# Eight-core graph attention layer: large loads in 2 KB packets, and the flag read ahead of the last store

**Trace summary.** How to read it: one execution, slowest core, us unless ns; L and a number is a source line. 1 busy time by engine, 2 the same in 40 slices (tenths; PEclk the granted TensorE clock), 3 DMA queues, 4 the chain that set the end, 5 groups by cost and what they waited for, 6 DMA issues and landing times.

```text
span 116.8 us, 1554 instructions; the slowest of 8 cores (112.6 to 116.8 us)
## 1 busy us (share of the span) xinstructions
PE 87.7 (75%) x412; PEld 63.3 (54%) x412; DVE 69.8 (60%) x217; ACT 52.4 (45%) x135; POOL 47.6 (41%) x69
## 2 busy tenths in 40 slices
PE   0619709997847866892858998999999998999400
PEld 0113105662525445480734776968898896899200
DVE  2034583686998179993788998786762554040420
ACT  3102410085314134940563545875868967437200
POOL 4001202056821725676209927757045703910400
PEclk9999999999999999999999999999999999999975
DMA  3999999999999721993011002000000000010020
GB/s 46 295 245 251 330 334 344 321 324 298 321 262 238 226 77 36 314 344 122 0 45 51 0 3 45 0 6 0 0 0 0 0 6 0 20 70 0 6 98 8
DMA packets 3713, 14.85 MB, mean 127 GB/s; under 512 B 626, under 2 KB 1650, under 8 KB 2420
## 3 DMA queue, kind: packets, MB, share of 16 engines
q1 hardware_dynamic: 2976, 13.11, 35.8%
q0 software_dynamic: 576, 1.57, 5.6%
q10 hardware_dynamic: 148, 0.02, 0.2%
HBM read 14.17 MB, written 0.52 MB: 126 GB/s over the span
## 4 chain that ended last, share of the span: by engine, by line
DMA 40%; PE 34%; DVE 8%; SPq 5%; issue 4%; ACT 2%; POOL 1%; DVEq 0%; POOLq 0%
DMA adjb<-in_adj 29%; PE ps L1081 12%; PE ps L1068 11%; DMA work<-in_x,raw 8%; PE ps L1014 3%; DMA work<-in_x,idx 3%; SPq L306 3%; PE ps L1051 2%; DVE raw L654 2%; PE ps L1007 1%; PE ps L986 1%; DVE st L791 1%; SPq L312 1%; PE ps L997 1%; POOL work L386 1%
## 5 line engine op out<-in xcount | busy, mean ns | idle before, releaser
L654 DVE FIND_INDEX8 raw<-ones,adjb 128x8 uint32<-128x2056 int32 x8 | 18.4, 2294 | 0.0
L500 ACT ACTIVATE work<-adjb 128x2048 uint8<-128x2048 int32 x8 | 15.3, 1916 | 0.1
L1068 PE MATMUL ps<-h1T,w 128*128 128x128 f32 x128 | 15.3, 276 | 0.0
L1068 PEld LDWEIGHTS ps<-h1T,w 128*128 128x128 f32 x128 | 15.1, 192 | 0.2
L386 POOL DMA_INDIRECT work<-in_x,raw x4 | 4.2, 1052 | 18.2 <-DVE raw L654 17.9
L528 ACT COPY work<-ps 128x256 f32<-128x256 f32 x12 | 4.5, 376 | 15.4 <-PE ps L986 15.3
L986 PE MATMUL ps<-ident,work 128*128 128x128 f32 x24 | 5.0, 290 | 8.1 <-DMA work<-in_x,raw 4.0
L943 PE MATMUL ps<-wqkv,xTs 128*128 128x512 f32 x16 | 9.4, 718 | 0.0
L986 PEld LDWEIGHTS ps<-ident,work 128*128 128x128 f32 x24 | 2.9, 147 | 11.9 <-DMA work<-in_x,raw 5.2
L386 POOL DMA_INDIRECT work<-in_x,near_idx x4 | 4.1, 1017 | 12.5 <-DVE near_idx L674 9.1
L997 PE MATMUL ps<-wqkv,work 128*128 128x256 f32 x32 | 8.4, 386 | 0.8 <-ACT Vs L512 0.7
(11 more groups left out here) (136 smaller groups left out, 190.8 us busy)
## 6 DMA issues: line engine op xcount, KB each, us to landing
adjb<-in_adj SPq DMA_DIRECT2D x8, 1024.0 KB, 21.7
w<-in_w1T SPq DMA_DIRECT2D x1, 1024.0 KB, 7.2
w<-in_w2T SPq DMA_DIRECT2D x1, 1024.0 KB, 11.3
wqkv<-in_wqkvT SPq DMA_DIRECT2D x1, 768.0 KB, 13.9
xTs<-in_xT SPq DMA_DIRECT2D x1, 512.0 KB, 15.5
xr<-in_x_own SPq DMA_DIRECT2D x1, 512.0 KB
out_rows<-ob SPq DMA_DIRECT2D x4, 128.0 KB, 1.7
wo<-in_woT SPq DMA_DIRECT2D x1, 256.0 KB
```

Of the source, the lines that this page charges most:

```text
L500: nc.scalar.activation(junk, adjb[:, i * UW:i * UW + HALF], ACT.Square, accum_out=sq[:, i:i + 1]).then_inc(squared, 1)
L654: nc.vector.max_index(raw[:, t, b * FOUND:(b + 1) * FOUND], ones8[:, :], adjb[:, i * UW:(i + 1) * UW]).then_inc(found, 1)
L1068: ins = nc.tensor.matmul(dst[:, j * P:(j + 1) * P], w1[:, k, c * P:(c + 1) * P], h1T[:, k, :], start=(k == 0), stop=(k == KD - 1))
```

**Timings so far.**

| | before |
|---|---|
| time, median of 3 | 117.92 us (117.32 to 118.32) |
| the profiled execution's own time | 118.64 us |
| its span, slowest core (core 1) | 116.8 us; cores 112.6 to 116.8 us |
| busy: PE, DVE, ACT, POOL | 87.7, 69.8, 52.4, 47.6 us |
| SyncE's queue (q1) | 2976 packets, 13.11 MB |
| issue to landing, median: half of adj / w1 / w2 | 21.7 / 7.2 / 11.3 us |
| issue to landing, median: gathers by raw / near_idx / idx | 9.5 / 6.6 / 4.8 us |

**Computes.**

```python
mask = adj.astype(float32) + eye(n)
q = (h @ Wq.T + bq).reshape(n, 8, 32)       # k and v likewise
scores = einsum('nhd,mhd->hnm', q, k) / sqrt(32)
scores = where(mask[None] == 0, -1e9, scores)
attn = softmax(scores, axis=-1)
ctx = einsum('hnm,mhd->nhd', attn, v).reshape(n, 256)
h1 = layer_norm(h + ctx @ Wo.T + bo, ln1_g, ln1_b)
ff = relu(h1 @ W1.T + b1) @ W2.T + b2
return layer_norm(h1 + ff, ln2_g, ln2_b)
```

**Modification.** The loads of adj, wqkv, xT, w1 and w2 get a limit of 512 elements (2 KB) for one run of the DMA; wo and x_own, whose runs are no longer than that, are left. SyncE waits for the flag and reads it between the third and the fourth store, no longer behind the last one.

```diff
--- before.py
+++ after.py
@@ -15,6 +15,7 @@
 MASKED = -1e9
 LIFT = 8e34
 OPEN = 3e38
+RUN = 512
 
 
 def steps(text):
@@ -303,13 +304,14 @@
         def _(sp):
             def load_adj(t, b):
                 i = 2 * t + b
-                sp.dma_start(adjb[:, i * UW:i * UW + HALF], adj[t * P:(t + 1) * P, b * HALF:(b + 1) * HALF]).then_inc(adj_in[i], 16)
+                sp.dma_start(adjb[:, i * UW:i * UW + HALF], adj[t * P:(t + 1) * P, b * HALF:(b + 1) * HALF],
+                             max_dma_last_dim=RUN).then_inc(adj_in[i], 16)
 
             def load_wqkv(_):
-                sp.dma_start(wqkv[:, :, :], wqkvT).then_inc(wqkv_in, 16)
+                sp.dma_start(wqkv[:, :, :], wqkvT, max_dma_last_dim=RUN).then_inc(wqkv_in, 16)
 
             def load_xT(_):
-                sp.dma_start(xTs[:, :, :], xT).then_inc(xT_in, 16)
+                sp.dma_start(xTs[:, :, :], xT, max_dma_last_dim=RUN).then_inc(xT_in, 16)
 
             def load_wo(_):
                 sp.dma_start(wo[:, :, :], woT).then_inc(wo_in, 16)
@@ -319,10 +321,10 @@
 
             def load_w1(_):
                 sp.wait_ge(gathered[T - 2][NEAR - 1], 16)
-                sp.dma_start(w1[:, :, :], w1T).then_inc(w1_in, 16)
+                sp.dma_start(w1[:, :, :], w1T, max_dma_last_dim=RUN).then_inc(w1_in, 16)
 
             def load_w2(_):
-                sp.dma_start(w2[:, :, :], w2T).then_inc(w2_in, 16)
+                sp.dma_start(w2[:, :, :], w2T, max_dma_last_dim=RUN).then_inc(w2_in, 16)
 
             take(LOADS, {"adj": load_adj, "wqkv": load_wqkv, "xT": load_xT, "wo": load_wo, "x_own": load_x_own, "w1": load_w1, "w2": load_w2})
 
@@ -331,12 +333,13 @@
                 t = v % T
                 sp.dma_start(out[t * P:(t + 1) * P, :], ob[v % 2][:, :]).then_inc(out_stored[v % 2], 16)
 
-            for v in range(T):
+            for v in range(T - 1):
                 store(v)
+            sp.wait_ge(flag_ready, 1)
+            nf = sp.value_load(flag[0:1, 0:1], min_val=0, max_val=1)
+            store(T - 1)
             for i in range(2):
                 sp.wait_ge(out_stored[i], 16 * T // 2)
-            sp.wait_ge(flag_ready, 1)
-            nf = sp.value_load(flag[0:1, 0:1], min_val=0, max_val=1)
             with sp.If(nf > 0):
                 for c in range(NCH):
                     if c > 0:
```

**Effect.** Run time went up by 7.5%.

| | before | after |
|---|---|---|
| time, median of 4 (same series) | 118.12 us (117.32 to 118.85) | 127.39 us (126.11 to 129.07) |
| ratio, 95% interval | | 1.075 (1.063 to 1.087), slower |
| the profiled execution's own time | 118.64 us | 129.07 us |
| its span, slowest core | 116.8 us (core 1) | 127.3 us (core 5); cores 121.4 to 127.3 us |
| busy: PE, DVE, ACT, POOL | 87.7, 69.8, 52.4, 47.6 us | 92.3, 70.3, 52.6, 47.5 us |

The medians are over all executions and the interval over the fast ones alone; the profiled execution of the kernel after was the slowest of its four, on both dies alike (medians 123.8 and 124.1 us).

A forecast was written before the change was run, and what follows sets the result against it. It took the kernel as bound by the DMA engines up to 42 us, then by a gather that TensorE awaits beside w1 and w2. Sum: 117.9 - 3 (gathers) - 0.6 (flag) = 114.3 us, range 110.8 to 118.8 us.

The forecast's parts named there:

- Step 1: Loads on SyncE's queue: bytes stay the same, packets of adj go from 8 KB to 2 KB, four times as many.
- Step 2: DMA-bound stretch up to 42 us: smaller packets cost no rate that shows; adj lands within about 1 us of before.
- The prediction's case for a slower kernel: Saturated engines: more packets cost 12% of rate over 34 us, 4 us, giving 121 us; slower by over 1%: 0.15.
- Step 3: Gather beside w1 and w2, awaited by TensorE: waits less between smaller packets, gaining 3 us of at most 5.8 us.
- Step 4: Kernel's end: the flag's read moves off the end, 0.6 us; it may delay the last store's issue by some of this.

**Why the prediction was wrong.**

It said 114.3 us (110.8 to 118.8) and faster; the kernel took 127.39 us in place of 118.12, 7.5% more.

**The main cause.** The limit of 512 on the loads counts bytes. The loads of adj, wqkv, xT, w1 and w2, which had moved in packets of 4 to 8 KB, went in packets of 512 bytes: 24480 packets on SyncE's queue in place of 2976, for the same 13.11 MB. Each packet takes time of its own, about 5.3 ns of a DMA engine (784 us of engine time in place of 669, over 21504 packets more; the same figure gives the 750 us with adj alone in small packets, and 722 us for 1 KB, where 716 were measured). Kernels with the packets of before lie between 636 and 669 us, so the figure may be as high as 6.9 ns; whether the time goes by in the engine or in the memory behind it, no run separates. The engines were already 98% busy from 12 to 20 us, so this time had nowhere to hide: the rate there fell from 337 to 242 GB/s, and tile 3's first half of adj was searched at 47.6 us in place of 39.9. With the limit raised to 2048, nothing else changed, the rate was 337 GB/s again and the kernel took 117.77 us against 117.21 before. With 1024 it took 121.31 against 117.40. With 512 on adj alone it took 124.64 against 117.21, ratio 1.069 (1.060 to 1.079): most of the loss, 7.4 of the 9.3 us, comes from adj. The rest, with wqkv, xT, w1 and w2, is not clear of the noise.

The Trainium skill, page DMA: Bandwidth & Descriptors, section Why small descriptors are slow (HBM only), gives a fixed overhead of about 3 cycles for each packet, beside one beat of 32 bytes a cycle, and 32 bytes of descriptor data for each operation. By that, 512 bytes take (16 + 3) / 16 = 1.19 times the time of their bytes and 2 KB 1.05 times; these are estimates. The trace agrees in kind and about in size: engine time grew by 17%. The rate of a saturated stretch fell by more, 28%. The section Specifications of the same page puts the least size for line rate at 512 bytes; here 512 bytes moved 242 GB/s where 4 to 8 KB moved 337, and the measurement decides.

**Step 1, "packets of adj go from 8 KB to 2 KB": this failed.** The prediction took the number in the diff for elements of four bytes. Everything behind it was about another kernel.

**Step 2, "smaller packets cost no rate that shows", so adj lands within about 1 us of before: wrong here, and its evidence was misread.** The cost of the packets was put at nothing; the search of tile 3's first half of adj began 7.7 us later. The step leaned on the stretch from 12 to 20 us at 337 GB/s, in which xT was thought to come in 2 KB runs. xT is contiguous on both sides and went in 4 KB packets, as the counts by size show. At a real 2 KB the conclusion holds all the same (337 and 315 GB/s from 12 to 20 and from 20 to 30 us, against 337 and 317), by luck as far as that evidence goes; at 1 KB (303 and 286) and at 512 bytes (242 and 240) it doesn't. The prediction's case for a slower kernel was the right mechanism with too small a size: 12% of rate and 4 us, where 28% and 7.7 us were measured.

**Step 3, "gathers beside w1 and w2 gain about 3 us": wrong by itself.** With true 2 KB packets the gathers by first index beside these loads landed in 7.9 us in place of 8.4, which is within the noise (8.9 us with the packets of before and the flag's read moved), and the time didn't fall. The contention is real: with w1 and w2 held back until that gather had landed, it took 3.45 us. But the size of the loads' packets changes it little and not in step: 8.6 us with 1 KB, 6.9 us with 512 bytes. One premise was wrong too: the gathers' packets do not hold 1 KB. In the kernel after 514 packets are left in the class from 2 KB to under 8 KB (25204 - 24690); 128 are wo's, and 384 of the others, at 4 KB, are just the gathers' 1.57 MB. And even the whole gain on the gather is worth little: held back, the time was 116.78 us against 117.40, ratio 0.991 (0.983 to 0.999), about 1 us; on the slowest core's chain of waits operations of VectorE and TensorE took the gather's place.

The Trainium skill, page DMA: Bandwidth & Descriptors, section Queues, rings and completion order, says that a DMA engine changes between queues only after a packet of some 9 to 17 descriptors. Read so, a turn of 2 KB descriptors, if it holds as many of them, moves a quarter of the bytes of one of 8 KB, and the gathers should have gained clearly; the traces (8.4 and 7.9 us) do not bear that out, and no run here looked at the turns themselves.

**Step 4, the flag's read moved ahead of the last store, 0.6 us: the right kind of gain, somewhat too large, and not seen in the time.** From the end of the last normalisation to the end of the span the median core took 4.2 us with this part alone, 4.6 us before. The time was 116.94 us against 117.21, ratio 0.9997 (0.9954 to 1.0041), which allows 0.5 us at most.

**The strongest rival for the loss, SyncE as the limit, holds a small part of it at most.** In the slow kernel's chain of waits SyncE's issuing has 25% of the span, and issuing wqkv alone took 6.36 us in place of 0.42. But with 512 bytes on adj alone the unchanged load of wqkv took 5.96 us to issue as well: the instruction waits behind the packets of others. With wqkv and xT issued by ScalarE's queue at the same time, the rate from 12 to 30 us was 255 GB/s (mean of the cores), against 243 with one queue and 323 before, and the kernel took 124.81 us against 117.21, ratio 1.070 (1.060 to 1.080). Open is the start: from 4 to 6 us the DMA engines of the slow kernel were only 68% busy, against 98% and more on every core of the kernel before, so over the first 8 us (59% busy in place of 73%) about 1 us of the delay may lie ahead of the engines (an estimate from these shares).

**What to carry to other kernels.**

Before a limit on the length of a DMA's run is costed, settle its unit and the packets that are there already: bytes of a load divided by the packets of its size class in the profile give both. Where the DMA engines are saturated, many more packets are time on the critical path; here 2 KB was harmless, 1 KB cost about 4 us (1 to 8) and 512 bytes about 9 us for 11.25 MiB. A long wait on the chain is worth less than its length when other work stands right behind it (5 us off the gather gave about 1 us): take the wait away in one run before counting on it.

**What the runs showed of the hardware.**

- Time in SyncE's issuing instructions follows the packets that wait ahead, not the load that is issued: the same load of wqkv took 0.42 us to issue in the kernel before and 5.96 us behind two halves of adj in packets of 512 bytes. Six loads of adj held SyncE for 26.0 us with two queues in use, while the DMA engines were 96% busy from 12 to 30 us.
- The gathers of 1 KB rows move in packets of 4 KB: 384 of them carry the 1.57 MB of the twelve gathers.
- The later stream of adj came with a lower clock. On the slow kernel's slowest core TensorE had a granted clock of 1.00 from 42 to 50 us, stood still from 50 to 56 us, and from 56 to 64 us its granted clock was 0.61, between the levels of 1.2 and 2.4 GHz (1.00 is 2.4); its busy time over the span was 92.3 us in place of 87.7, for the same instructions. How much of that reached the end was not measured.
